# Stack transfers of one group from two queues, half of the values copied by ScalarE, output bias added at the end of the attention

## The chip, the cores and the metric

The kernel runs on one core of one Trainium2 chip. The metric is the device time in microseconds (us) of one execution. The core has five engines with an instruction stream each: TensorE (PE, with its weight loads as PEld), VectorE (DVE), ScalarE (ACT), GpSimd (POOL) and SyncE (SP), and 16 DMA engines that move data between HBM and SBUF for whichever engine issues a transfer. The engines order their work by semaphores.

## The reference, cut to what matters

Four layers work on one sequence of 1024 rows of 256 values. Each adds an attention and a feed-forward part to x:

```python
x = x + _L0_attn_ref(_layernorm(x), ...)   # 16 heads of 16, rotary, layernorm of q and k, causal
x = x + _L0_ffn_ref(_layernorm(x), W1, W2, W3)
x = x + _L1_attn_ref(_layernorm(x), ...)   # 16 heads of 16, causal, biases on Q, K, V and O
x = x + _L1_ffn_ref(_layernorm(x), ...)
x = x + _L2_attn_ref(...) ; x = x + _L2_ffn_ref(...)   # recurrence, mixture of experts
x = x + _L3_attn_ref(...) ; x = x + _L3_ffn_ref(...)
```

Only the attentions of layers 0 and 1 are touched. Both are of this kind (the biases are the point here):

```python
q, k = x @ Wq + bq, x @ Wk + bk            # layer 0: rotary and layernorm on both
v    = x @ Wv + bv
w    = softmax(where(causal, q @ k.T / sqrt(16), -inf))
out  = (w @ v).reshape(1024, 256) @ Wo + bo
```

## The kernel before

The kernel is a chain of stages. Each stage is one block of five instruction streams, and at the end of a block all engines meet: each drains its own work, and only then does any engine begin the next stage. After that meeting GpSimd also clears the semaphores of the stage.

For layers 0 and 1 the stages are: a norm (and in layer 0 the rotary stage), `split_stage`, `attention_stage`, `out_stage`, and then the feed-forward part, which begins with a norm of x.

**split_stage (line 413).** Queries and keys must enter the score products in more than bfloat16 precision. Eight units (two feature halves f, queries or keys w, two column halves c) are each taken from PSUM by ScalarE (line 464), cast to bfloat16 by VectorE (line 478), the remainder made by VectorE (line 482), its bfloat16 part made by ScalarE (line 458) and the third part by VectorE (line 474). SP writes the parts of each f and w to a scratch tensor in HBM (`write`, line 492, 768 KB each; there are four: queries and keys of the first half, then of the second). Then the parts are read back as stacks: `read_stack` (line 402) issues six transfers of 128 KB for one group of four heads and one of queries or keys, each to 16 partitions. All of this is one SP queue: write 0, write 1, wait for the first, read the queries' stack of group 0 (six transfers), wait for the second, read the keys' stack of group 0 (six transfers), write 2, write 3. TensorE also makes the values v, eight tiles of 128 rows by 256 (line 450, float32 in layer 0, three float32r products in layer 1), each into the PSUM bank of a unit that is done, and VectorE adds the bias as it copies them out (line 489), after its part of the eight units.

**attention_stage (line 649).** TensorE waits for all twelve transfers of group 0 (line 700) before its first score product. The scores are made twice: once for the row maxima (line 705, with the causal mask at line 708), reduced by VectorE (line 806), once transposed for the exponentials (line 729), which ScalarE takes (line 786). GpSimd zeroes the upper triangle of the diagonal tiles (line 795), TensorE sums probabilities times values (line 745). The order on TensorE is written out ahead by a small model (`order_of_products`, line 559). The negated maxima are split by VectorE (line 813 and on) and are put by SP under the queries' stack (`place`, line 836). SP reads groups 1 to 3 in this stage; `read_group(1)` (line 831) waits until the transfers of group 0 have landed, and `place(0)` stands behind it. VectorE's stream ends with the last maxima, before the stage ends.

**out_stage (line 855).** TensorE transposes the attention's result by tiles (line 882), VectorE divides by the sums (lines 940 and 942), TensorE transposes back (line 892) and ScalarE copies (line 931), TensorE multiplies by Wo (line 900), VectorE adds to x (line 947). VectorE's stream begins with one addition of the output bias to the whole of x, 2048 values per partition (line 951), and waits for it. In layer 0 TensorE first turns the weights of the next stage with eight float32 matrix products (line 911), which VectorE finishes in between (lines 961, 962); in layer 1 it does not.

Of the kernel before, what the change touches and what calls it, by code (L numbers as in the profile page):

```python
# [12 lines left out]
P = 128  # L13
N = 1024
D = 256
# [385 lines left out]

def read_stack(sp, m, g, w):

    for slot, part in enumerate(PARTS_OF[w]):
        src = m.scratch[w, part, g * GH * HD:(g + 1) * GH * HD, :].rearrange("(h d) n -> d h n", d=HD)
        sp.dma_start(m.stacks[w][slot:STK:NSLOT, g, :, :], src).then_inc(m.stacked, 16)


STACK_SIGNALS = 2 * NSLOT * 16


@stage
def split_stage(nc, own, m, tag, v_all, xs, ws, v_bias, w_ready, bias, scale=None, z=None):
# [10 lines left out]
    with ExitStack() as tmp:  # L424
        parts = m.parts.rearrange("p (w f i n) -> p w f i n", w=2, f=KD, i=3)
        whole, rest = (tmp.enter_context(nc.sbuf_tensor(tag + n, [P, 2, CH], F32)) for n in ("whole", "rest"))
        ps = tmp.enter_context(nc.psum_tensor(tag + "ps", [P, len(UNITS), CH], F32))
        block = tmp.enter_context(nc.Block())

        def part(u, i):  # L430
# [3 lines left out]
        @block.tensor  # L434
        def _(pe):
            pe.wait_ge(*w_ready)
            for u, (f, w, c) in enumerate(UNITS):
                if z is None:
                    for k, b, a, start, stop in products(len(xs)):
                        ins = pe.matmul(ps[:, u, :], ws[b][:, k, w * D + f * P:w * D + f * P + P],  # L440
                                        xs[a][:, k, c * CH:c * CH + CH], start=start, stop=stop)
                else:
                    for j in range(CH // P):
                        ins = pe.transpose(ps[:, u, j * P:j * P + P],
                                           z[:, c * (CH // P) + j, w * D + f * P:w * D + f * P + P], m.ident[:])
                ins.then_inc(full, 1)
            for t in range(T):
                pe.wait_ge(rest_s, t + 1)
                for k, b, a, start, stop in products(len(xs)):
                    ins = pe.matmul(ps[:, t, 0:D], xs[a][:, k, t * P:t * P + P], ws[b][:, k, 2 * D:3 * D],  # L450
                                    start=start, stop=stop)
                ins.then_inc(v_full, 1)

        @block.scalar
        def _(act):
# [4 lines left out]
            for u, (f, w, c) in enumerate(UNITS):  # L460
# [5 lines left out]
                if u > 0:  # L466
                    middle(u - 1)
            middle(len(UNITS) - 1)

        @block.vector  # L470
        def _(dve):
# [13 lines left out]
            third(len(UNITS) - 1)  # L485
            heads = lambda a: a.rearrange("p (g j d) -> p g j d", g=GROUPS, j=GH)
            for t in range(T):
                dve.wait_ge(v_full, t + 1)
                dve.tensor_tensor(v_all[:, :, t, :, 0:HD], heads(ps[:, t, 0:D]), heads(v_bias), ALU.add)

        @block.sync
        def _(sp):
# [10 lines left out]
            write(1)  # L503
            for w in range(2):
                sp.wait_ge(m.written[w], 16)
                read_stack(sp, m, 0, w)
            write(2)
            write(3)


# [137 lines left out]
@stage  # L648
def attention_stage(nc, ctx, m, tag, v_all, oT):

# [13 lines left out]
    with ExitStack() as tmp:  # L664
# [22 lines left out]
        def _(pe):  # L687
# [8 lines left out]
            def max_scores(i, n):  # L696
                p, t, j, heads, lo, width = MAXIMA[n]
                g, qc = PHASES[p]
                if qc == 0 and (n == 0 or MAXIMA[n - 1][0] < p):
                    pe.wait_ge(m.stacked, (g + 1) * STACK_SIGNALS)  # L700
                free(i)
# [97 lines left out]
        def _(dve):  # L799
# [23 lines left out]
            for i, (kind, n) in enumerate(ITEMS):  # L823
                if kind == "max":
                    maximum(i, n)
                    if n + 1 == MAXIMA_UP_TO[MAXIMA[n][0]]:
                        split_max(MAXIMA[n][0])

        @block.sync
        def _(sp):  # L830
            def read_group(g):
                sp.wait_ge(m.stacked, g * STACK_SIGNALS)
                for w in range(2):
# [20 lines left out]
@stage  # L854
def out_stage(nc, ctx, m, tag, w, w_ready, bias, oT=None, att=None, turned=None):

    names = ("_tr1", "_norm", "_tr2", "_aT", "_mm", "_res", "_rz", "_had_mm", "_had_b", "_had_v", "_biased")  # L860
    tr1, norm, tr2, aT_s, mm, res, rzs, had_mm, had_b, had_v, biased = (sem(nc, ctx, tag + x) for x in names)
    with ExitStack() as tmp:
# [71 lines left out]
        def _(dve):  # L934
# [13 lines left out]

            if bias is not None:
                b = bias.unsqueeze(1).to_broadcast([P, T, D])  # L950
                dve.tensor_tensor(m.x[:], m.x[:], b, ALU.add).then_inc(biased, 1)
                dve.wait_ge(biased, 1)
            def butterflies(level):
# [1133 lines left out]
def build(nc, ap, out):  # L2087

    with ExitStack() as ctx:
# [58 lines left out]
        def stack_buffers(stack, layer):  # L2148
# [3 lines left out]
            m.scratch = nc.dram_tensor("scratch" + layer, [2, 3, D, N], BF16, kind="Internal").ap()  # L2152
            m.stacked = ctx.enter_context(nc.semaphore("stacked" + layer))
            m.stacked_ones = ctx.enter_context(nc.semaphore("stacked_ones" + layer))
            m.written = [ctx.enter_context(nc.semaphore("written%s_%d" % (layer, n))) for n in range(2 * KD)]

        def attention(stack, layer, v_all, wa, ready, bias, turned=None):
            oT = sb("oT" + layer, [P, GROUPS, N], stack=stack)
            attention_stage(nc, ctx, m, "at" + layer, v_all, oT)
            out_stage(nc, ctx, m, "o" + layer, wa[:, :, 3 * D:4 * D], ready, bias, oT=oT, turned=turned)  # L2160

# [147 lines left out]
        with ExitStack() as last:  # L2309
# [8 lines left out]
            with ExitStack() as tmp:  # L2318
# [4 lines left out]
                single_key_stage(nc, ctx, m, wa3, (s["wa3"], 64), att, blocks)  # L2323
                out_stage(nc, ctx, m, "o3", wa3[:, :, 3 * D:4 * D], (s["wa3"], 64), None, att=att)

# [60 lines left out]
```

## Time and profile before

| | us |
|---|---|
| median of 3 runs | 967.69 |
| lowest and highest of them | 963.4, 969.59 |
| profiled execution | 962.79 |
| its span from first to last instruction | 961.0 |
| mean granted TensorE clock | 0.901 |

| engine | busy us | share of the span |
|---|---|---|
| TensorE | 797.6 | 83% |
| VectorE | 624.4 | 65% |
| ScalarE | 387.0 | 40% |
| GpSimd | 153.4 | 16% |

A row of the timeline gives the start in us, the time in us, the engine (PEld is TensorE's weight load, a q behind an engine's name is its queue of issues), the line, the operation with output and inputs by the program's names, how many instructions are merged in the row, and in brackets the idle time of the engine before it and what ended it. A stage of layer 0 and the same one of layer 1 have the same lines; their names differ (at0, at1; s0, s1; o0, o1).

### The profile page before, as it was taken

Reading aid. Unit: us, or ns where it says so; the run is one execution under the profiler, and the core shown is the slowest. Engines: PE = TensorE matmul, PEld = TensorE weight load, DVE = VectorE, ACT = ScalarE, POOL = GpSimd, SP = SyncE. Lnnn points to the kernel's source line nnn. Section 1 sums busy time; section 2 is a strip of 40 time slices with the busy share of each in tenths; the row PEclk is TensorE's granted clock in tenths of the full one; section 3 lists DMA queues with packets and bytes.
Section 4 is the critical chain, followed back from the end, with each engine's and each line's share of the span. In section 5 each row is a group of like instructions: output and inputs, shape, how many; then the busy total and the mean of one; then the engine's idle time right before and its main releaser. Section 6 shows DMA issues by size and latency. Waiting matters only on the chain. (4 is left out here: it accounts for less than half of the span.)

```text
span 961.0 us, 12407 instructions
## 1 busy us (share of the span) xinstructions
PE 797.6 (83%) x4306; PEld 513.8 (53%) x4306; DVE 624.4 (65%) x1318; ACT 387.0 (40%) x655; POOL 153.4 (16%) x208
## 2 busy tenths in 40 slices
PE   6256899987899678999986896669999999478796
PEld 5143344325688553334255786555556666266575
DVE  6887888808774689788346977452267771265764
ACT  3141457683521423666746432541122222043543
POOL 1800121120020001112210000105112221100143
PEclk9666899999899787999998997769999999888798
DMA  6227300000000472200007000993201110310000
GB/s 206 93 81 217 103 2 1 3 2 1 1 1 1 147 246 84 67 3 2 2 1 127 1 1 1 326 375 113 66 28 45 45 45 27 109 45 1 1 23 22
DMA packets 49554, 63.96 MB, mean 67 GB/s; under 512 B 12534, under 2 KB 34806, under 8 KB 49494
## 3 DMA queue, kind: packets, MB, share of 16 engines
q1 hardware_dynamic: 47622, 58.05, 19.7%
q0 software_dynamic: 1872, 5.13, 1.5%
q8 instruction: 35, 0.57, 0.3%
q14 instruction: 25, 0.20, 0.1%
HBM read 50.30 MB, written 15.51 MB: 68 GB/s over the span
## 5 line engine op out<-in xcount | busy, mean ns | idle before, releaser
L806 DVE TENSOR_REDUCE at1mx<-at1ps_s 128x1 f32<-128x512 f32 (+3 forms) x152 | 90.7, 655 | 17.5 <-PE at1ps_s L708 10.4
L806 DVE TENSOR_REDUCE at0mx<-at0ps_s 128x1 f32<-128x512 f32 (+3 forms) x152 | 90.7, 655 | 17.0 <-PE at0ps_s L708 10.0
L786 ACT ACTIVATE at1probs<-at1ps_e 128x1024 f32<-128x1024 f32 (+3 forms) x96 | 73.8, 809 | 45.9 <-PE at1ps_e L729 45.5
L786 ACT ACTIVATE at0probs<-at0ps_e 128x1024 f32<-128x1024 f32 (+3 forms) x96 | 73.8, 809 | 45.5 <-PE at0ps_e L729 45.2
L1070 PE MATMUL f2ps<-gu_raw,f2xT_b 128*128 x184 | 82.9, 593 | 1.0 <-ACT f2xT_b L1145 1.0
L1163 ACT ACTIVATE f2sg<-f2ps 128x512 f32<-128x512 f32 x31 | 18.5, 598 | 134.3 <-PE f2ps L1070 100.9
L705 PE MATMUL at0ps_s<-ks,qs 96*128 96x512 bf16 (+3 forms) x192 | 58.1, 364 | 6.8 <-DMA ks<-scratch 5.3
L705 PE MATMUL at1ps_s<-ks,qs 96*128 96x512 bf16 (+3 forms) x192 | 58.0, 363 | 6.0 <-DMA ks<-scratch 4.4
L1239 DVE TENSOR_TENSOR f2h<-f2sg,f2ps 128x512 f32<-128x512 f32 x31 | 21.3, 686 | 61.6 <-ACT f2sg L1163 42.1
L1070 PEld LDWEIGHTS f2ps<-gu_raw,f2xT_b 128*128 128x128 f32 x184 | 34.8, 190 | 35.5 <-issue 34.4
L729 PE MATMUL at1ps_e<-qs,ks 99*128 99x512 bf16 (+3 forms) x192 | 46.7, 339 | 4.1 <-ACT at1probs L786 2.3
L729 PE MATMUL at0ps_e<-qs,ks 99*128 99x512 bf16 (+3 forms) x192 | 46.7, 339 | 3.9 <-ACT at0probs L786 1.8
L1290 POOL DMA_INDIRECT rows_out<-xT,f2x_in x23 | 29.0, 1259 | 124.8 <-DVE xT L1227 124.8
L795 POOL TENSOR_SCALAR_AFFINE_SELECT at0probs<-at0probs 128x256 f32<-128x256 f32 x64 | 25.8, 409 | 143.0 <-ACT at0probs L786 142.5
L795 POOL TENSOR_SCALAR_AFFINE_SELECT at1probs<-at1probs 128x256 f32<-128x256 f32 x64 | 25.8, 409 | 140.7 <-ACT at1probs L786 140.2
L1098 PE MATMUL f2ps<-dn_raw,xT 128*128 x184 | 43.7, 380 | 1.1 <-DVE xT L1227 1.1
L745 PE MATMUL at0ps_v<-at0probs,v_all 128*32 128x512 f32 (+3 forms) x384 | 41.8, 498 | 0.1
L745 PE MATMUL at1ps_v<-at1probs,v_all 128*32 128x512 f32 (+3 forms) x384 | 41.8, 498 | 0.1
L705 PEld LDWEIGHTS at0ps_s<-ks,qs 96*128 96x128 bf16 x192 | 18.9, 104 | 43.0 <-DVE at0mx L806 28.3
L705 PEld LDWEIGHTS at1ps_s<-ks,qs 96*128 96x128 bf16 x192 | 18.9, 105 | 42.1 <-DVE at1mx L806 28.2
L1098 PEld LDWEIGHTS f2ps<-dn_raw,xT 128*128 128x128 f32 x184 | 33.2, 190 | 5.3 <-issue 1.7
L1708 PE MATMUL f1ps_o<-f1part_dn,f1hpart 128*128 128x256 f32 x192 | 27.7, 312 | 6.5 <-DVE f1hpart L1835 6.5
(400 smaller groups left out, 1772.1 us busy)
## 6 DMA issues: line engine op xcount, KB each, us to landing
gu_raw<-in_L_ffn_w_gate_up SPq DMA_DIRECT2D x8, 1024.0 KB, 12.4
scratch<-parts SPq DMA_DIRECT2D x8, 768.0 KB, 3.8
qs<-scratch SPq DMA_DIRECT2D x48, 128.0 KB, 2.8
ks<-scratch SPq DMA_DIRECT2D x48, 128.0 KB, 2.8
dn_raw<-in_L_ffn_w_down SPq DMA_DIRECT2D x8, 512.0 KB, 12.2
f2x_in<-slots_in SPq DMA_DIRECT2D x23, 129.0 KB, 2.0
slots_in<-in_c_empty SPq DMA_DIRECT2D x1, 2944.0 KB, 17.2
traw<-in_L_ffn_w_gate_up SPq DMA_DIRECT2D x1, 2048.0 KB, 11.6
```

Source lines behind the costliest of these rows:

```text
L705: ins = pe.matmul(ps_s[:, i % MAX_BANKS, a:a + width], qs[0:STK, g, j + h, qt * P:qt * P + P], ks[0:STK, g, j + h, lo:lo + width], start=T ...
L729: ins = pe.matmul(ps_e[:, v % SCORE_PAIRS, i, 0:n], ks[0:ROWS, g, j, kt * P:kt * P + P], qs[0:ROWS, g, j, lo:lo + n], start=True, stop=True)
L745: ins = pe.matmul(ps_v[32 * j:32 * j + 32, CH - n:CH], v_all[:, g, kt, j, :], probs[:, (s * GH + j) % PROBS, 0:n], start=(kt == 0), stop=( ...
L786: act.activation(probs[:, slots(v), 0:n], ps_e[:, v % SCORE_PAIRS, :, 0:n], ACT.Exp, scale=HD ** -0.5)\
L795: pool.affine_select(pair, pair, [[0, PAIR], [1, P]], ALU.is_ge, 0.0, base=0, channel_multiplier=-1)\
L806: dve.tensor_reduce(mx[:, p % 2, lo // CH, j:j + heads, t], rows_of, AX.X, ALU.max).then_inc(s_red, 1)
L1070: ins = pe.matmul(o, xT_b[:, a % 2, k, :], w, start=(k == 0), stop=(k == KD - 1))
L1098: ins = pe.matmul(ps[:, 6, 0:D], hT[:, b % 2, f, :], w, start=(f == 0), stop=(f == FT - 1))
L1163: act.activation(sg[:, u % 2, :], ps[:, u % 2, :], ACT.Silu).then_inc(sgs, 1)
L1239: dve.tensor_tensor(h[:, u % 2, :], sg[:, u % 2, :], ps[:, 2 + u % 2, :], ALU.mult).then_inc(hs, 1)
L1290: pool.indirect_dma_start(ys[:, :], bass.IndirectOffsetOnAxis(ap=dest, axis=0), y[:, b % YS, :], None)\
L1708: ins = pe.matmul(ps_o[:, c % 2, t, :], hpart[:, a, j, t * P:t * P + P], parts[1][wp][:, blk * 4 + j, :], start=(blk == 0 and j == 0 and t ...
```

## The change

It has three parts, each in layers 0 and 1.

1. In `split_stage` SP issues the six transfers of the queries' stack of group 0 and the first two of the keys'. GpSimd waits for the same write of the keys to scratch and issues the other four on its own queue, with a semaphore of their own, `stacked_by_pool`. TensorE waits for both counts before the first scores; `read_group(1)` on SP waits for SP's eight alone.
2. The values of tiles 4 to 7: TensorE adds the bias itself, as one more product of a row of ones with the bias row in float32, and ScalarE copies the tile from PSUM after its part of the units. VectorE keeps tiles 0 to 3 as they were.
3. The output bias is added to x as the last instruction of VectorE in `attention_stage`, no longer as the first of `out_stage`.

```diff
-def read_stack(sp, m, g, w):
-    for slot, part in enumerate(PARTS_OF[w]):
+def read_stack(eng, m, g, w, slots=range(NSLOT), signal=None):
+    for slot in slots:
+        part = PARTS_OF[w][slot]
         src = m.scratch[w, part, g * GH * HD:(g + 1) * GH * HD, :].rearrange("(h d) n -> d h n", d=HD)
-        sp.dma_start(m.stacks[w][slot:STK:NSLOT, g, :, :], src).then_inc(m.stacked, 16)
+        eng.dma_start(m.stacks[w][slot:STK:NSLOT, g, :, :], src).then_inc(m.stacked if signal is None else signal, 16)
 
 STACK_SIGNALS = 2 * NSLOT * 16
+BY_SP = 2
+
+def stacked_by_sp(g):
+    return (g + 1) * STACK_SIGNALS - 16 * (NSLOT - BY_SP)
...
                 for k, b, a, start, stop in products(len(xs)):
                     ins = pe.matmul(ps[:, t, 0:D], xs[a][:, k, t * P:t * P + P], ws[b][:, k, 2 * D:3 * D],
-                                    start=start, stop=stop)
+                                    start=start, stop=stop and t < T // 2)
+                if t >= T // 2:
+                    ins = pe.matmul(ps[:, t, 0:D], m.ones[0:1, :].to_broadcast([1, P]), v_bias[0:1, :],
+                                    start=False, stop=True)
                 ins.then_inc(v_full, 1)
...
             middle(len(UNITS) - 1)
+            for t in range(T // 2, T):
+                act.wait_ge(v_full, t + 1)
+                act.activation(v_all[:, :, t, :, 0:HD], heads(ps[:, t, 0:D]), ACT.Copy)
...
-            for t in range(T):
+            for t in range(T // 2):
                 dve.wait_ge(v_full, t + 1)
                 dve.tensor_tensor(v_all[:, :, t, :, 0:HD], heads(ps[:, t, 0:D]), heads(v_bias), ALU.add)
...
-            for w in range(2):
-                sp.wait_ge(m.written[w], 16)
-                read_stack(sp, m, 0, w)
+            sp.wait_ge(m.written[0], 16)
+            read_stack(sp, m, 0, 0)
+            sp.wait_ge(m.written[1], 16)
+            read_stack(sp, m, 0, 1, range(BY_SP))
             write(2)
             write(3)
+
+        @block.gpsimd
+        def _(pool):
+            pool.wait_ge(m.written[1], 16)
+            read_stack(pool, m, 0, 1, range(BY_SP, NSLOT), m.stacked_by_pool)
...
-                    pe.wait_ge(m.stacked, (g + 1) * STACK_SIGNALS)
+                    pe.wait_ge(m.stacked, stacked_by_sp(g))
+                    pe.wait_ge(m.stacked_by_pool, 16 * (NSLOT - BY_SP))
...
                     if n + 1 == MAXIMA_UP_TO[MAXIMA[n][0]]:
                         split_max(MAXIMA[n][0])
+            dve.tensor_tensor(m.x[:], m.x[:], out_bias.unsqueeze(1).to_broadcast([P, T, D]), ALU.add)
...
             def read_group(g):
-                sp.wait_ge(m.stacked, g * STACK_SIGNALS)
+                sp.wait_ge(m.stacked, stacked_by_sp(g - 1))
...
-            if bias is not None:
-                b = bias.unsqueeze(1).to_broadcast([P, T, D])
-                dve.tensor_tensor(m.x[:], m.x[:], b, ALU.add).then_inc(biased, 1)
-                dve.wait_ge(biased, 1)
```

## Rows read from the trace of the kernel before

**Rows 1.** Windows: length, busy us of PE, PEld, DVE, ACT, POOL, clock, DMA share, GB/s.

```profile
78.90:215.75 136.85, 128.53 (x904) 49.83 (x904) 98.28 (x196) 79.41 (x113) 25.76 (x64) 0.93 0.16 46
352.20:489.40 137.20, 128.56 (x904) 49.72 (x904) 98.25 (x196) 79.41 (x113) 25.76 (x64) 0.93 0.15 45
```

**Rows 2.** Timeline of SP's queue around the end of the split, layer 0.

```profile
68.08 0.36 SPq L497 DMA_DIRECT2D scratch<-parts  x1
...
73.10 3.78 SPq L406 DMA_DIRECT2D ks<-scratch  x6
...
76.29 0.59 SPq L406 DMA_DIRECT2D ks<-scratch  x1
...
78.86 5.03 SPq L406 DMA_DIRECT2D qs<-scratch  x6
...
87.92 3.05 SPq L841 DMA_DIRECT2D qs<-at0rows  x4
```

**Rows 3.** Issues to landing: second write, last keys' transfer, all of line 406 (min/median/max).

```profile
scratch<-parts SPq DMA_DIRECT2D x1, 768.0 KB, 3.7
...
ks<-scratch SPq DMA_DIRECT2D x1, 128.0 KB, 2.6
...
DMA to landing us min/median/max: 2.4/2.8/5.2
```

**Rows 4.** Source view of the split's block end: when it lets TensorE go.

```profile
L424 PEldq EVENT_SEMAPHORE  x2: 51/51/51, 78.4 to 351.5; - x2
```

**Rows 5.** Timeline of the other engines there, layer 0.

```profile
72.37 1.47 DVE L474 TENSOR_TENSOR parts<-s0rest,parts 128x512 bf16<-128x512 f32 x2
72.48 0.63 ACT L458 ACTIVATE parts<-s0rest 128x512 bf16<-128x512 f32 x1 [1.03 <-DVE s0rest L482]
...
73.75 2.73 DVE L489 TENSOR_TENSOR v_all<-s0ps,l0b 128x256 f32<-128x256 f32 x8
...
78.98 0.27 PE L705 MATMUL at0ps_s<-ks,qs 96*128 96x128 bf16 x1 [5.35 <-DMA ks<-scratch]
```

**Rows 6.** Source and timeline, later stage: GpSimd's transfers (min/median/max ns), VectorE beside them.

```profile
L1285 POOL DMA_INDIRECT slots_in<-xn,f2slot_i x16: 957/961/1174, 655.8 to 675.0; - x16
...
DMA to landing us min/median/max: 2.4/2.6/2.9
...
707.10 1.69 POOL L1290 DMA_INDIRECT rows_out<-xT,f2x_in  x1 [31.16 <-DVE xT L1227]
...
718.74 0.95 POOL L1290 DMA_INDIRECT rows_out<-xT,f2x_in  x1 [4.67 <-DVE xT L1227]
...
706.74 1.22 DVE L2071 TENSOR_TENSOR tern_b<-tern_a,tern_limit 128x1024 bf16<-128x1024 bf16 x1
```

**Rows 7.** Timeline where VectorE's stream ends in the attention of layer 0.

```profile
193.06 0.18 DVE L821 TENSOR_TENSOR at0mst<-at0rest,at0mst 128x16 bf16<-128x16 f32 x1
...
193.43 0.41 POOL L795 TENSOR_SCALAR_AFFINE_SELECT at0probs<-at0probs 128x256 f32<-128x256 f32 x1 [0.63 <-ACT at0probs L786]
...
195.85 1.07 PE L745 MATMUL at0ps_v<-at0probs,v_all 128*32 128x512 f32 x8
```

**Rows 8.** Timeline of the start of `out_stage`, layer 0 (first row) and layer 1.

```profile
220.52 0.26 DVE L940 RECIPROCAL o0rz<-o0ps 128x16 f32<-128x16 f32 x1 [2.17 <-PE o0ps L882]
...
489.67 2.29 DVE L951 TENSOR_TENSOR x<-x,l1b 128x2048 f32<-128x2048 f32 x1 [22.82 <-PEq L664]
...
492.77 0.44 PE L892 MATMUL o1ps<-ident,o1a_tm 128*128 128x128 f32 x2 [2.03 <-DVE o1a_tm L942]
...
495.34 0.42 DVE L947 TENSOR_TENSOR x<-o1ps,x 128x256 f32<-128x256 f32 x1 [0.94 <-PE o1ps L900]
...
498.05 0.43 DVE L947 TENSOR_TENSOR x<-o1ps,x 128x256 f32<-128x256 f32 x1 [1.14 <-PE o1ps L900]
...
499.57 0.42 DVE L947 TENSOR_TENSOR x<-o1ps,x 128x256 f32<-128x256 f32 x1 [0.37 <-PE o1ps L900]
```

**Rows 9.** Window of `out_stage` of layer 1, columns as in rows 1.

```profile
495.00:498.00 3.00, 3.00 (x13) 2.58 (x12) 1.10 (x3) 0.38 (x1) 0.00 (x0) 0.57 0.00 0
```

More of the change, by code:

```diff
@@ L428, in split_stage @@
         block = tmp.enter_context(nc.Block())
+        heads = lambda a: a.rearrange("p (g j d) -> p g j d", g=GROUPS, j=GH)
         def part(u, i):
@@ L485, in _ @@
             third(len(UNITS) - 1)
-            heads = lambda a: a.rearrange("p (g j d) -> p g j d", g=GROUPS, j=GH)
-            for t in range(T):
+            for t in range(T // 2):
                 dve.wait_ge(v_full, t + 1)
@@ L648, in attention_stage @@
 @stage
-def attention_stage(nc, ctx, m, tag, v_all, oT):
+def attention_stage(nc, ctx, m, tag, v_all, oT, out_bias):
     qs, ks = m.stacks
@@ L854, in out_stage @@
 @stage
-def out_stage(nc, ctx, m, tag, w, w_ready, bias, oT=None, att=None, turned=None):
-    names = ("_tr1", "_norm", "_tr2", "_aT", "_mm", "_res", "_rz", "_had_mm", "_had_b", "_had_v", "_biased")
-    tr1, norm, tr2, aT_s, mm, res, rzs, had_mm, had_b, had_v, biased = (sem(nc, ctx, tag + x) for x in names)
+def out_stage(nc, ctx, m, tag, w, w_ready, oT=None, att=None, turned=None):
+    names = ("_tr1", "_norm", "_tr2", "_aT", "_mm", "_res", "_rz", "_had_mm", "_had_b", "_had_v")
+    tr1, norm, tr2, aT_s, mm, res, rzs, had_mm, had_b, had_v = (sem(nc, ctx, tag + x) for x in names)
     with ExitStack() as tmp:
@@ L2153, in stack_buffers @@
             m.stacked = ctx.enter_context(nc.semaphore("stacked" + layer))
+            m.stacked_by_pool = ctx.enter_context(nc.semaphore("stacked_by_pool" + layer))
             m.stacked_ones = ctx.enter_context(nc.semaphore("stacked_ones" + layer))
@@ L2158, in attention @@
             oT = sb("oT" + layer, [P, GROUPS, N], stack=stack)
-            attention_stage(nc, ctx, m, "at" + layer, v_all, oT)
-            out_stage(nc, ctx, m, "o" + layer, wa[:, :, 3 * D:4 * D], ready, bias, oT=oT, turned=turned)
+            attention_stage(nc, ctx, m, "at" + layer, v_all, oT, bias)
+            out_stage(nc, ctx, m, "o" + layer, wa[:, :, 3 * D:4 * D], ready, oT=oT, turned=turned)
         with ExitStack() as ffn0:
@@ L2323, in build @@
                 single_key_stage(nc, ctx, m, wa3, (s["wa3"], 64), att, blocks)
-                out_stage(nc, ctx, m, "o3", wa3[:, :, 3 * D:4 * D], (s["wa3"], 64), None, att=att)
+                out_stage(nc, ctx, m, "o3", wa3[:, :, 3 * D:4 * D], (s["wa3"], 64), att=att)
             m.xp = x_parts(last, "x7")
```

## The prediction, made before the changed kernel was run

> **What bounds the kernel now.** I read the windows by stage first, then the timeline of each engine at the three seams that the change touches, and the chain of waits only to see that it lies in the last stage and says nothing of these. The stages stand one behind another with a meeting of all engines between them, so a stage that ends earlier moves all behind it, and the whole question is what each seam is worth. The attentions of layers 0 and 1 take 136.85 and 137.20 us with TensorE busy 128.5 us in each [rows 1]: TensorE, fed by VectorE's maxima and ScalarE's exponentials, bounds them. The change removes nothing inside this stretch. It can bring time only before the first score, and in the stage behind.
>
> First seam: TensorE's first score comes at 78.98 in layer 0, after 5.35 us idle, released by a transfer to the keys' stack [rows 5]. SP issued the last of these at 76.29 and it took 2.6 us to land [rows 2, 3]: 78.89. The block's end let TensorE go at 78.43 [rows 4], so the landing was last, by about 0.4 us. So both must move; whatever moves only the landing gains 0.4 us. SP is late at the block's end too, since it issues six keys' transfers in 3.78 us (0.63 each) from 73.10 [rows 2] and only then its two writes.
>
> Second seam: VectorE's stream ends at 193.24 in layer 0 [rows 7] and has nothing until the block ends; the row of layer 1's addition shows 22.82 us of idle time before it [rows 8]. Third seam: in layer 1's `out_stage` the addition runs from 489.67 to 491.96, and TensorE, idle for 2.03 us, goes on at 492.77 [rows 8].
>
> **Part 1, the four transfers on GpSimd.** The second write was issued at 68.08 and landed after 3.7 us [rows 2, 3]: 71.8. SP at that time still issues the queries' transfers, until 73.1, so GpSimd can begin 1.3 us before SP could, and beside it. SP: two keys' transfers at 73.10 and 73.73, the last landed at 73.73 + 2.6 = 76.3; then the two writes, at 0.6 each, done at 75.6. So SP's side could let the block end 2.4 us earlier and the scores begin about 2.4 us earlier (four issues of 0.63 = 2.5). GpSimd's side decides. No plain transfer from GpSimd is in the trace. Its price is bounded below by SP's issue, 0.63, and above by the indirect ones: 16 in 19.2 us from 655.8 to 675.0, 1.28 each, of which 0.96 is busy [rows 6]. A transfer of line 1285 lands 2.6 us after its start, as SP's do. With 0.63: last start 71.85 + 1.9 = 73.75, landed at 76.4, level with SP: gain 2.4. With 1.28: last start 75.7, landed 78.3: gain 0.6. The pieces are fewer than in an indirect transfer of 128 rows and no list is read, so I take between them, 1.1: last start 75.15.
>
> Two things work against it. SP's two writes of 768 KB now come at 74.4 and 75.0, with 1.5 MB in front of or beside GpSimd's last transfers; transfers of line 406 took up to 5.2 us when they ran beside writes [rows 3]. From a queue of its own GpSimd's share is not behind all of it, so I add 0.2 us, and keep 2.6 more as the upper end. And VectorE: one and the same GpSimd transfer takes 0.95 us alone and 1.69 when it starts at 707.10, inside a VectorE operation with two SBUF inputs that began at 706.74 [rows 6]. In the split VectorE runs two such operations from 72.37 to 73.84 [rows 5]; the third, at line 482, stands just before. I add 0.2 us, bounded by 0 and by 2.0 (the first transfer held from 71.85 to 73.84). So: landed at 75.15 + 2.6 + 0.4 = 78.15 instead of 78.86, gain 0.7 us in each layer, 1.4 together, with ends of a gain of 2.4 and a loss of 6 (start held to 73.84, then three times 1.99 and a landing after 5.2: 85.0).
>
> The Trainium skill (SBUF — State Buffer, section "The 'DVE blocks DMA' trap") says that only VectorE's fast copy modes keep GpSimd from writing descriptors, and infers that a two-input operation doesn't. The last cast of the split ends before 72.37, so by that rule the 0.2 us would be 0 and the gain 0.9 per layer; the 1.69 against 0.95 speaks the other way, though those transfers read a list too. The same skill (DMA: Bandwidth & Descriptors, section "Rules for kernel authors") says that a second queue saves issue time alone, not bandwidth; 128 KB per 0.63 us is what SP's issues allow here.
>
> Behind it: `read_group(1)` waits for SP's eight, landed at 76.3, and for the block's end, now set by GpSimd's last issue (about 76.2); it can start about 2 us before the 78.86 of before. So `place(0)`, at 87.92 in before behind its twelve transfers [rows 2], is not held up: it needs TensorE and VectorE, which move by 0.7 only. TensorE's second wait costs one semaphore check.
>
> **Part 2, the values.** VectorE's eight copies ran from 73.75 to 76.48 [rows 5], 0.34 each; with four it is done at 75.1. ScalarE's last part of the units ends at 73.11 [rows 5], then four copies of a kind that takes 0.4 to 0.6: done by 75.5. TensorE's four additional bias products lie in the 5.35 us in which it idles [rows 5]. Nothing of this ends last: SP did at 78.1 and GpSimd will at about 76.2. I cost the part at 0. If GpSimd were as quick as SP, VectorE's 76.48 would be what ends the block, so the part protects at most 1 us per layer.
>
> **Part 3, the output bias.** In layer 0 the addition in `out_stage` is free already: VectorE idles another 2.17 us behind it, until the transposes that stand behind TensorE's weight products [rows 8]. Gain 0. In layer 1 it is not: the first tile's transposes are half of TensorE's work from 489.67 to 492.77 - 2.03 = 490.74, so ready at 490.2, with the signal 490.4. Then VectorE could begin at 490.4 and not at 492.0: 1.6 us (bounds: 1.2 and 2.29, the whole addition).
>
> More may hang on that idle time. In the same stage the additions to x start at 495.34, 498.05, 499.57 [rows 8]: 2.71 us for a tile, then 1.52. In the window 495 to 498 TensorE is busy throughout, at a granted clock of 0.57 [rows 9], so mostly at 1.2 GHz; the stretch before it holds the idle 2.03 us. One slow tile costs 1.2 us, a half-slow one ahead of it some 0.5: 1.7. I take it as regained, since TensorE stays at work if it doesn't wait for the addition; the lower end is 0.
>
> The moved addition needs 2.29 us of VectorE at 193.27, in 22 us of idle time. But it has two SBUF inputs and GpSimd's triangle operations (0.41 us each, the first at 193.43) read and write SBUF. If it holds them as the transfer of rows 6 was held, two wait until 195.56 and end at 196.0 and 196.4; TensorE needs them at 195.85 [rows 7]. The delay is 0.1 to 0.5 us per layer; I take 0.3, so 0.6 together. The skill (same page, section "Who interferes with whom") says just that: such an operation and a GpSimd operation that reads SBUF exclude each other. Without it the sum is 0.6 better.
>
> **Sum.** -1.4 (part 1) - 1.6 - 1.7 (part 3) + 0.6 = -4.1 us. On the profiled execution of 962.79 us: 958.7. That execution lies below all three runs (963.4 the lowest); against their median of 967.69 the same difference gives 963.6.
>
> **Rivals.** (a) The clock in `out_stage` falls all the same, at another tile, because the block's end leaves TensorE idle anyway: -2.4, 965.3. For it: the clock's mean is 0.93 in the attentions too [rows 1], so it falls elsewhere in shorter waits; against: from 489.67 on the wait was the longest. (b) GpSimd's queue as quick as SP's: part 1 gives -4.8, the sum -7.5, 960.2. (c) The other side: GpSimd's issue is the new last one. Each transfer costs 1.99 (1.69 and the gap of 0.3) and starts at 72.4: last start 78.4, landed 81.0, a loss of 2.1 us per layer, and with a landing of 5.2, beside the two writes, 4.7. The latter gives +9.4 - 3.3 + 0.6 = +6.7: 974.4. It decides from the point where the four together land 0.7 + 2.0 us later than forecast. Against it: line 1285 keeps 1.28 sixteen times. (d) The change does nothing: GpSimd lands when SP did, the addition is given back: between -1 and +1, 967.7.
>
> **How the numbers follow.** Forecast 45%, (a) 22%, (b) 13%, (c) 8%, (d) 12%. The runs of before differ by 6 us among themselves, so a median can lie 2 to 3 us off on either side; (b) at 960.2 less 3 and (d) at 967.7 and a little more give 957.5 to 968.5, which leaves out (c) and a part of the edges. About 1% (9.7 us) is what a measurement of this kernel can tell. Even (b) stays short of that: faster 6%, slower 2% (the worst of (c)), within it 92%.
>
> **What would show it.** Right: GpSimd's four issues start near 71.9 (and 345 in layer 1) and take 1.0 to 1.3 each; the first score at 78.2 and 351.5; VectorE's addition at 193, triangle operations bunched behind it; layer 1's first reciprocal 0.7 us after the stage begins and no tile of 2.7 us. Wrong: issues of 2 us, first scores after 79, a clock below 1.0 in that stage, or an attention that is no longer 136.8 us.

## The result and the profile after

| | before, us | after, us |
|---|---|---|
| median of 20 runs | 968.27 | 965.8 |
| lowest and highest | 963.4, 971.04 | 961.36, 967.83 |
| profiled execution | 962.79 | 963.86 |
| its span | 961.0 | 962.1 |
| mean granted TensorE clock | 0.901 | 0.905 |

The ratio of after to before is 0.9974, with an interval of 0.9962 to 0.9986: the change takes 2.5 us (0.26%) off. 4.1 us were forecast.

The two profiled executions stand the other way round (+1.1 us of span), so they must be compared stage by stage. The marks are read from the timeline: "split" is the first unit that ScalarE takes in that stage, "score" TensorE's first score, "reciprocal" VectorE's first one in `out_stage`, "norm" VectorE's first row of the norm behind it.

| stretch, us | before | after | touched by |
|---|---|---|---|
| start to split, layer 0 | 59.4 | 60.5 | nothing |
| split to first score, layer 0 | 19.6 | 19.7 | parts 1, 2 |
| first score to first reciprocal, layer 0 | 141.5 | 142.3 | part 3 |
| from there to the split of layer 1 | 110.6 | 111.7 | nothing |
| split to first score, layer 1 | 21.1 | 20.5 | parts 1, 2 |
| first score to first reciprocal, layer 1 | 139.7 | 136.3 | part 3 |
| from there to the norm | 14.8 | 13.1 | part 3 |
| mixture of experts, a stage behind it | 210.8 | 213.7 | nothing |
| the rest | 243.4 | 244.2 | nothing |

Until the norm of layer 1 the changed kernel is 2.6 us ahead; behind it, in work that no part touches, it loses 3.7. The experts' stage took 212.8 to 215.5 us in the profiles of all other kernels here, so the 210.8 of before is a lucky one. Such a stage moves by several us between executions of equal work, and a single profile can't carry a sum of 4 us.

**The split's end.** Timeline of SP's queue, then of GpSimd, layer 0, kernel after. This split began 1.1 us later than that of before, so subtract 1.1 to compare with [rows 2]:

```profile
69.56 4.57 SPq L407 DMA_DIRECT2D qs<-scratch  x6
74.18 1.23 SPq L407 DMA_DIRECT2D ks<-scratch  x2
75.45 1.11 SPq L511 DMA_DIRECT2D scratch<-parts  x2
80.03 4.14 SPq L407 DMA_DIRECT2D qs<-scratch  x6
```

```profile
73.18 2.30 POOL L407 DMA_DIRECT2D ks<-scratch  x4 [26.24 <-DMA scratch<-parts]
```

GpSimd issues four transfers in 2.30 us, 0.58 each, no slower than SP. SP is done at 76.6, which is 75.5 in the time of before. But the transfers land late. DMA issues of 75.0 to 75.4, kernel after (median us from issue to landing last):

```profile
ks<-scratch SPq DMA_DIRECT2D x1, 128.0 KB, 4.9
ks<-scratch POOLq DMA_DIRECT2D x1, 128.0 KB, 4.6
```

GpSimd's last one was issued at 74.97, so it landed at 79.6, and SP's last one, issued at 74.81, at 79.7. Source view of the line of the block's end, kernel after (minimum, median and maximum ns, first and last start):

```profile
L431 POOLq DRAIN  x2: 5293/5390/5487, 74.5 to 348.9; - x2
...
L431 SPq DRAIN  x2: 122/122/122, 76.6 to 351.0; - x2
...
L431 PEldq EVENT_SEMAPHORE  x2: 51/51/51, 80.0 to 354.5; - x2
```

The same view of before has, for GpSimd:

```profile
L424 POOLq DRAIN  x2: 41/41/41, 59.0 to 329.0; - x2
```

GpSimd's drain lasts 5.3 us, until 0.2 us behind its last landing, and only then do the engines meet: 80.0, against 78.4 + 1.1 = 79.5 in [rows 4]. SP's drain takes 0.12 us with 1.5 MB of its writes in flight. TensorE's first score names the new releaser, the block's end, where [rows 5] named a transfer:

```profile
75.22 0.69 PE L462 MATMUL s0ps<-l0b,ones 1*128 1x256 f32 x2
80.23 0.26 PE L726 MATMUL at0ps_s<-ks,qs 96*128 96x128 bf16 x1 [4.32 <-PEq L431]
```

The first of these two rows is a bias product of part 2, 0.69 us for one tile, in idle time.

In layer 1 part 2 does more than the prediction, which read layer 0 alone, allowed for. TensorE makes the values there until the end of the stage, with a bias product every 1.53 us, and ScalarE's last copy waits for the last of them (timeline of ScalarE, kernel after):

```profile
353.18 0.38 ACT L483 ACTIVATE v_all<-s1ps 128x256 f32<-128x256 f32 x1 [1.15 <-PE s1ps L462]
```

ScalarE is done at 353.6 and SP at 351.1; the engines meet at 354.5. So in layer 1 ScalarE stands only 0.9 us in front of the block's end, and with part 2 in place no queue for the transfers, however quick, could have moved that end by more.

**VectorE's moved addition.** Timeline where VectorE's stream ends in layer 0, kernel after (compare [rows 7]):

```profile
195.00 2.28 DVE L849 TENSOR_TENSOR x<-x,l0b 128x2048 f32<-128x2048 f32 x1
...
195.27 4.02 POOL L816 TENSOR_SCALAR_AFFINE_SELECT at0probs<-at0probs 128x256 f32<-128x256 f32 x5 [0.63 <-ACT at0probs L807]
...
197.69 1.32 PE L766 MATMUL at0ps_v<-at0probs,v_all 128*32 128x512 f32 x8
```

The triangle operations, 0.41 us each and apart in [rows 7], are bunched behind the addition, and the products of values that read them take 1.32 us, not 1.07. The source view of the triangle operations, kernel after, has the one that was held (minimum, median and maximum ns):

```profile
L816 POOL TENSOR_SCALAR_AFFINE_SELECT at0probs<-at0probs x64: 404/408/2283, 95.5 to 216.3; 128x256 f32<-128x256 f32 x64
```

The longest of layer 1 takes 2280 ns. In the kernel before none takes more than 442.

**out_stage of layer 1.** Timeline, kernel after (compare [rows 8]):

```profile
490.42 1.07 PE L904 MATMUL o1ps<-ident,oT 128*128 128x128 f32 x8 [0.95 <-PEq L684]
491.08 0.26 DVE L962 RECIPROCAL o1rz<-o1ps 128x16 f32<-128x16 f32 x1 [21.55 <-PE o1ps L904]
...
491.86 0.44 PE L914 MATMUL o1ps<-ident,o1a_tm 128*128 128x128 f32 x2 [0.37 <-DVE o1a_tm L964]
...
493.94 0.42 DVE L969 TENSOR_TENSOR x<-o1ps,x 128x256 f32<-128x256 f32 x1 [0.46 <-PE o1ps L922]
...
495.46 0.42 DVE L969 TENSOR_TENSOR x<-o1ps,x 128x256 f32<-128x256 f32 x1 [0.37 <-PE o1ps L922]
...
496.98 0.42 DVE L969 TENSOR_TENSOR x<-o1ps,x 128x256 f32<-128x256 f32 x1 [0.37 <-PE o1ps L922]
```

Its window 493 to 496 (columns as in [rows 1]) has the clock at 1.00 where [rows 9] had 0.57:

```profile
493.00:496.00 3.00, 3.00 (x21) 2.70 (x21) 2.08 (x7) 0.75 (x2) 0.00 (x0) 1.00 0.00 0
```

The reciprocal starts 0.66 us behind the stage's first transposes, TensorE idles 0.37 us, not 2.03, and every tile is 1.52 us apart. From those transposes to the norm it takes 504.23 - 490.42 = 13.81 us, against 506.83 - 489.67 = 17.16 before.

### The profile page after: what moved, and what is told of

It is laid out like the page before. It is cut to its first block and busy times, and to the rows that moved or that the text cites. A ratio compares the mean times of both kernels' runs of the same rounds, so it can differ in the third digit from the quotient of the medians.

```text
span 962.1 us, 12434 instructions
## 1 busy us (share of the span) xinstructions
PE 800.7 (83%) x4322; PEld 514.8 (54%) x4322; DVE 621.5 (65%) x1310; ACT 389.6 (40%) x663; POOL 161.4 (17%) x216
## 3 DMA queue, kind: packets, MB, share of 16 engines
q1 hardware_dynamic: 46982, 57.00, 19.7%
## 5 line engine op out<-in xcount | busy, mean ns | idle before, releaser
L726 PEld LDWEIGHTS at1ps_s<-ks,qs 96*128 96x128 bf16 x192 | 18.4, 102 | 39.7 <-DVE at1mx L827 29.9
```

The lines of the kernel that those rows point to most:

```text
L726: ins = pe.matmul(ps_s[:, i % MAX_BANKS, a:a + width], qs[0:STK, g, j + h, qt * P:qt * P + P], ks[0:STK, g, j + h, lo:lo + width], start=T ...
```

## The experiments

The first question was which part brings the 2.5 us. Each part alone, then parts 2 and 3 together:

> The kernel before with part 3 alone: the output bias is added at the end of the attention, SP issues all twelve transfers, VectorE copies all values. Theory: out_stage of layer 1 is 3.3 us shorter (17.2 to 13.8 from TensorE's first transpose to the norm behind it), each attention 0.3 to 0.8 us longer from its first score to its end, because GpSimd's triangle operations wait for the long addition: in all -2 us, ratio 0.998. Rival (the addition costs nothing where it is now): -3.3 us, ratio 0.9965. Rival (all of the gain of the change comes from the values and the clock): -0.5 us or nothing.

Edit against before: the addition of `out_stage` removed, and behind the last `split_max`

```diff
+            dve.tensor_tensor(m.x[:], m.x[:], out_bias.unsqueeze(1).to_broadcast([P, T, D]), ALU.add)
```

Measured: 0.9967 (0.9951 to 0.9984), which is -3.2 us. (Gains in us are here and below the ratio times the time of before.) Part 3 alone brings as much as all three.

> The kernel before with part 1 alone: four of the keys' transfers from GpSimd's queue. Theory: GpSimd's drain at the block's end lasts until its own transfers have landed (5.3 us in the changed kernel), and the block's end, 0.4 us of meeting and 0.4 us to the first score stand behind it, so the first score comes 0.1 to 0.3 us later than before, in each layer: +0.3 us in all, ratio 1.0003, not told from 1. Rival (the queue brings what was forecast, and something else holds the changed kernel): first scores 0.7 us earlier, -1.4 us in all.

Edit: part 1 of the change, `v` and the addition as before. Measured: 0.9993 (0.9978 to 1.0008), -0.7 us and not to be told from nothing. Split to first score took 19.7 and 20.6 us, against 19.6 and 21.1. Its `out_stage` showed something else. The addition is still there, and yet no tile is slow (VectorE, layer 1, kernel with part 1 alone):

```profile
489.48 2.29 DVE L966 TENSOR_TENSOR x<-x,l1b 128x2048 f32<-128x2048 f32 x1 [22.82 <-PEq L678]
...
494.66 0.42 DVE L962 TENSOR_TENSOR x<-o1ps,x 128x256 f32<-128x256 f32 x1 [0.45 <-PE o1ps L915]
...
496.18 0.42 DVE L962 TENSOR_TENSOR x<-o1ps,x 128x256 f32<-128x256 f32 x1 [0.37 <-PE o1ps L915]
```

TensorE idled for the same 2.03 us as before, and in every window of 1 us from 8 us before the stage to 4 us into it it was as busy as in the kernel before, to within 0.02 us. Yet the granted clock stayed at 1.00 here, and there it fell to 0.50 behind these windows, for some 3 us. So that idle time doesn't always cost the clock behind it. From TensorE's first transposes to the norm the stage takes 15.47 us here, against 17.16 before and 13.81 with the addition moved: 1.66 us are the addition's, 1.69 the slow tile's.

> The kernel before with part 2 alone: bias of four value tiles by TensorE, copy by ScalarE. Theory: in layer 1 TensorE works 0.8 us longer per tile with a bias product (3 us in all), stands idle for 1 to 1.7 us and not 4.5 before the first score, and keeps its full clock, so the attention of layer 1 is 1 to 2 us shorter, at the same time of the first score: -1.5 us, ratio 0.9985. In layer 0 nothing. Rival (hidden, as forecast): 0 in both layers. Rival (the clock at that place was chance): the attention of layer 1 is 137.2 us in this run too.

Edit: part 2 alone, all twelve transfers on SP. Measured: 0.9988 (0.9975 to 1.0001), -1.2 us, with 19.7 and 20.7 us to the first scores: no gain beyond the interval. Its `out_stage` has the slow tile (14.8 us from the first reciprocal to the norm).

> The changed kernel without part 1: SP issues all twelve transfers again. Theory: its first scores come when they come in the changed kernel, within 0.3 us, so its time is the changed kernel's: ratio 0.9970 to the kernel before (bias alone 0.9967, values alone 0.9988, so between 0.9955 and 0.9975). Rival (part 1 brings 1.4 us as forecast): 0.9988 to 0.9990, that is slower than the changed kernel.

Edit against the changed kernel:

```diff
-BY_SP = 2
+BY_SP = NSLOT
...
-        @block.gpsimd
-        def _(pool):
-            pool.wait_ge(m.written[1], 16)
-            read_stack(pool, m, 0, 1, range(BY_SP, NSLOT), m.stacked_by_pool)
...
-                    pe.wait_ge(m.stacked_by_pool, 16 * (NSLOT - BY_SP))
```

Measured: 0.9969 (0.9952 to 0.9987), -3.0 us, with 19.8 and 20.6 us to the first scores. Taking part 1 out of the changed kernel loses nothing. Over nine profiles the two stretches to the first scores add up to 39.5 to 40.3 us in the three with part 1 as it stands, and to 39.7 to 40.7 in the six without it.

**Why part 1 brings nothing.** Two causes were in question: the drain, and landings made late by full DMA engines. For the drain, a transfer for which nobody waits was added to the kernel before, so that nothing but the drain can feel it:

> The kernel before, with one more transfer of 64 KB from SBUF to HBM, issued by GpSimd in the split when VectorE has copied the last value (76.5 in layer 0), and for which nobody waits. Theory (GpSimd's drain at the block's end waits for the landing of its own transfers): the drain ends about 3 us after the issue, at 79.6, the block's end moves from 78.4 to about 80 and the first score from 79.0 to 80.4, and likewise in layer 1; the first score then has the block's end as its releaser. Rival (the drain waits for the issue alone, or the 5.3 us in the changed kernel had another cause): the drain ends at about 77.5, and block's end and first score stay at 78.4 and 79.0 (times from the block's own start, which may shift by 1 us).

Edit against before, cut to the transfer:

```diff
+        @block.gpsimd
+        def _(pool):
+            pool.wait_ge(v_out, T)
+            pool.dma_start(m.extra, m.ident[:]).then_inc(m.extra_sent, 16)
```

(`v_out` counts VectorE's copies of the values.) Measured in one profiled execution of 969.69 us. Its source view of the block's end, then its timeline:

```profile
L424 POOLq DRAIN  x2: 2425/3438/4450, 77.0 to 353.3; - x2
...
L424 PEldq EVENT_SEMAPHORE  x2: 51/51/51, 81.6 to 355.9; - x2
```

```profile
77.01 0.78 POOL L513 DMA_DIRECT2D extra<-ident  x1 [30.95 <-DVEq L424]
...
81.87 0.26 PE L710 MATMUL at0ps_s<-ks,qs 96*128 96x128 bf16 x1 [8.03 <-PEq L424]
```

The drain grows from 0.04 to 4.45 us, the block ends at 81.6, and split to first score takes 22.2 us instead of 19.6. Nothing waited for the transfer itself. Its landings (DMA issues, layer 0, then layer 1, us last):

```profile
extra<-ident POOLq DMA_DIRECT2D x1, 64.0 KB, 4.3
extra<-ident POOLq DMA_DIRECT2D x1, 64.0 KB, 2.3
```

The two drains last 4.45 and 2.43 us from the issue, the two landings 4.3 and 2.3: GpSimd's drain waits for its own transfers to land.

Then the same four transfers from ScalarE's queue:

> The changed kernel with the four transfers issued by ScalarE instead of GpSimd, after its last part of the units and before its four value copies. Theory (what spoils part 1 is GpSimd's drain): ScalarE's drain, like SP's, doesn't wait for landings; the transfers start at 74.2 in the changed kernel's times, 0.6 each, the last landed by 79.0 and the block ended by 77.5 to 78, so the first score comes at about 79.0 and not 80.2, 1 us earlier in each layer: ratio to the kernel before 0.9955 (changed kernel: 0.9974). Rival (the two writes behind which they land are what holds the first score): landings after 79.5, no gain over the changed kernel.

Edit against the changed kernel, whose GpSimd block in the split is removed:

```diff
             middle(len(UNITS) - 1)
+            act.wait_ge(m.written[1], 16)
+            read_stack(act, m, 0, 1, range(BY_SP, NSLOT), m.stacked_by_pool)
```

Measured: 1.0001 (0.998 to 1.0023), 967.5 beside 967.74. Source view of the block's end and timeline of this kernel:

```profile
L431 PEldq EVENT_SEMAPHORE  x2: 51/51/51, 77.5 to 354.3; - x2
```

```profile
73.28 2.79 ACTq L407 DMA_DIRECT2D ks<-scratch  x4
...
80.66 0.27 PE L724 MATMUL at0ps_s<-ks,qs 96*128 96x128 bf16 x1 [5.56 <-DMA ks<-scratch]
```

The block ends at 77.5, and the first score still waits until 80.66, now for the landing. The last transfer was issued at 75.45 and took 5.1 us. So ScalarE's drain doesn't wait for its landings, and GpSimd's drain is only half of it; without it the landings end last. ScalarE's copies of the values come later too (76.1), and in layer 1, where ScalarE is done at 354.1, they set the block's end (354.3). The first scores come 20.4 and 21.9 us behind the split, against 19.7 and 20.7 in the kernel with part 3 alone: 2 us, which take most of the 3 that part 3, present here too, brings.

> As e6, and the late addition of the output bias made in eight pieces of 256 values instead of one of 2048. Theory (the long addition holds GpSimd's triangle operations, and these TensorE's values): the triangle operations wait no more than 0.4 us each, the first values product behind it takes 1.07 us and not 1.32, 0.3 us less per layer than e6, which the trace shows and the times do not. Rival (no lock between the two): triangle operations bunched as with the one long addition.

Edit: the one above, and the addition in eight pieces (below). Measured: 0.9996 (0.9977 to 1.0015); 21.2 and 22.0 us to the first scores. No better.

Are the landings late because of SP's two writes of 768 KB?

> The changed kernel with the last two writes to scratch (768 KB each) taken out of the split and issued in the attention behind read_group(1). Theory (the four transfers land 4.0 to 4.6 us after their issue because the two writes run beside them, and GpSimd's drain passes that on to the block's end): now they land after 2.6 to 3 us, GpSimd's drain takes some 3.5 us and not 5.4, and the first score comes 1.5 us earlier in each layer: 18.2 us after the first unit in layer 0 where the changed kernel has 19.7 and the kernel before 19.6. place(0) stands behind two more issues and may lose 0.5 of it. Time: ratio to the kernel before 0.9945 to 0.996. Rival (GpSimd's transfers land late for themselves, whatever runs beside them): landings stay at 4 us and the first score at 19.7.

Edit against the changed kernel:

```diff
             read_stack(sp, m, 0, 1, range(BY_SP))
-            write(2)
-            write(3)
```

with both writes issued by SP in the attention, between `read_group(1)` and `place(0)`. Measured: 0.9993 (0.9966 to 1.0021). The block's end, the DMA issues of 74.0 to 75.5, and the windows there (DMA share and GB/s last):

```profile
L431 POOLq DRAIN  x2: 4706/4855/5004, 74.6 to 352.1; - x2
```

```profile
ks<-scratch POOLq DMA_DIRECT2D x4, 128.0 KB, 3.8
```

```profile
76.00:77.00 1.00, 0.00 (x0) 0.00 (x0) 0.32 (x1) 0.00 (x0) 0.00 (x0) 0.53 0.99 240
77.00:78.00 1.00, 0.00 (x0) 0.00 (x0) 0.00 (x0) 0.00 (x0) 0.00 (x0) 0.50 0.98 240
```

With no write in flight GpSimd's landings still take 3.8 us (4.0 in the changed kernel) and SP's last 4.7 (4.9), and the DMA engines are full (0.98 and 0.99) at 240 GB/s. So the writes were not the main cause. What is left is that two queues' transfers are in flight together: SP's landed in 2.6 us where it issued alone [rows 3]. The 19.4 us to the first score are what the changed kernel's second profile has with the writes. And the writes cost something where they went. SP's queue, then TensorE, of this kernel:

```profile
87.43 1.13 SPq L867 DMA_DIRECT2D scratch<-parts  x2
88.96 4.06 SPq L861 DMA_DIRECT2D qs<-at0rows  x4
```

```profile
94.15 0.61 PE L748 MATMUL at0ps_e<-qs,ks 99*128 99x512 bf16 x1 [1.78 <-DMA qs<-at0rows]
```

`place(0)`, 3.05 us in [rows 2], takes 4.06 here and its rows arrive late; layer 0 takes 145.8 us from first score to first reciprocal, against 140.1 to 142.4 in the kernels that leave the writes in the split. Only a part of that is shown to be the writes': TensorE's waits for rows of `place` grew from 2.1 us in the changed kernel to 3.1. TensorE's busy time grew by 2.8 us, at a granted clock of 0.91 instead of 0.93, and such a stretch comes without late writes too (below); whether the late writes bring it on in layer 0, where both kernels that have them show it, is open. In layer 1, whose waits grew by 1.7, the stretch took 137.9 us, nothing unusual.

> As e7 (ScalarE's queue, late addition in eight pieces), with the last two writes moved as in e9. Theory: landings of the four take 2.6 to 3 us (5.2 in e6), and no drain waits for them: the first score comes 18.0 us after the first unit in layer 0 (20.5 in e6), so 2.5 us per layer less than e6 and e7, ratio to the kernel before 0.9945. It is level with e9 within 0.5 us per layer, since both then wait for the landings. Rival (the writes don't hold the landings): 20.5 to 21 us as in e6 and e7.

Edit: late writes, ScalarE's queue and eight pieces together. Measured: 0.9986 (0.9958 to 1.0015). The first score of layer 0 comes 19.0 us behind the split, the earliest of all runs, 0.6 better than before; layer 0's attention is again long (145.4), at a clock of 0.91.

**Does the lock cost anything, and how far can the result be trusted?** The changed kernel again, part 3 alone again, and part 3 with the addition cut:

> The changed kernel once more, for a comparison on the same chip: 0.9974 again, within 0.9962 to 0.9986, and a second trace. Theory: first score 19.7 us after the first unit in layer 0 and 20.5 to 20.8 in layer 1; landings of GpSimd's transfers 4 us; out_stage of layer 1 at 13.1 us. Where the profiled execution's stages that the change doesn't touch (12 us of difference at most among runs so far: the mixture of experts 210.8 or 213.7) fall is open.

Measured: 0.9998 (0.9971 to 1.0026), 966.03 beside 967.31. The first interval (0.9962 to 0.9986) and this one overlap; the gain of the change is at the edge of what such a comparison can see. Layer 1 took 140.2 us from first score to first reciprocal, not 136.3, and TensorE's granted clock there was 0.90, not 0.95.

> e1 once more on another occasion, to see whether its 0.9967 holds and for a second trace of out_stage. Theory: out_stage of layer 1 at 13.1 to 13.2 us from the first reciprocal to the norm (14.8 where the addition stands in it), ratio 0.9955 to 0.998. Rival (the slow tile there is chance and not due to the addition): out_stage at 14.8 us in this trace.

Measured: 0.9973 (0.9953 to 0.9993), -2.6 us.

> The kernel before with part 3 alone and the late addition in eight pieces. Theory: the gain of e1 (0.9967) and 0.3 us per layer beside it, since GpSimd's triangle operations are held for at most one piece of 0.42 us: 0.9955 to 0.997, and in the trace the first product of values behind the end of VectorE's stream takes 1.07 us, not 1.32. Rival (nothing of the 3.3 us is there, and e1 was a lucky draw): 0.999 and above.

Edit: part 3 alone, with its addition written as

```diff
+            for t in range(T):
+                dve.tensor_tensor(m.x[:, t, :], m.x[:, t, :], out_bias, ALU.add)
```

Measured: 0.9956 (0.9934 to 0.9978), 963.23 us in the median of 7 runs, so -4.3 us, the best of all kernels here. Timeline at the end of VectorE's stream in layer 0:

```profile
193.95 3.38 DVE L839 TENSOR_TENSOR x<-x,l0b 128x256 f32<-128x256 f32 x8
...
195.34 0.51 POOL L805 TENSOR_SCALAR_AFFINE_SELECT at0probs<-at0probs 128x256 f32<-128x256 f32 x1 [0.70 <-ACT at0probs L796]
...
196.18 0.55 POOL L805 TENSOR_SCALAR_AFFINE_SELECT at0probs<-at0probs 128x256 f32<-128x256 f32 x1 [0.33 <-ACT at0probs L796]
```

The triangle operations are apart again, at most 0.14 us longer than alone, and the products of values take 1.06 us. The pieces take 3.38 us of VectorE instead of 2.28, in its 22 idle ones. Between this kernel and the undivided addition on the same chip (963.23 and 964.14 us) the intervals overlap: that the hold is gone is shown, that the median is better for it is not.

## Why the prediction was right or wrong

**Part 1: wrong, forecast -1.4 us, measured 0.** Three of its steps failed.

1. *The issue of a plain GpSimd transfer, taken as 1.1 us.* It is 0.75 for the first and 0.51 to 0.57 for the others. The bound from the indirect transfers, to which I had gone near, was the wrong neighbour; SP's 0.63 was the right one. The start, forecast for 71.9, was at 73.18 - 1.1 = 72.1. Had this step alone been off, rival (b) would have come about in layer 0 (-2.4); in layer 1 ScalarE's copies left 0.9 at most. The 0.2 us for VectorE's operations with two SBUF inputs should have been 0: in layer 1 GpSimd's four transfers start at 347.57, beside the same operations, and take 0.51 each, the first too, so the 0.24 us more of layer 0's first one have another cause, which no run shows. That agrees with the inference of the Trainium skill that the prediction set aside, that such an operation doesn't delay GpSimd's transfers (SBUF — State Buffer; it stands in the section "Who interferes with whom").
2. *The landing, taken as 2.6 + 0.4 us.* It is 4.6 for the last transfer, and 4.9 for SP's. I had taken the landing time of one queue for two, and not asked whether the DMA engines were free. SP's two keys' transfers, forecast to have landed at 76.3, landed at 79.7 - 1.1 = 78.6 beside GpSimd's. Windows of before, then of after (DMA share and GB/s last):

```profile
74.00:75.00 1.00, 0.00 (x0) 0.00 (x0) 1.00 (x4) 0.00 (x0) 0.00 (x0) 1.00 0.73 246
...
76.00:77.00 1.00, 0.00 (x0) 0.00 (x0) 0.49 (x2) 0.00 (x0) 0.00 (x0) 1.00 0.65 201
```

```profile
75.00:76.00 1.00, 0.91 (x4) 0.29 (x2) 1.00 (x4) 0.06 (x2) 0.49 (x1) 1.00 1.07 334
...
77.00:78.00 1.00, 0.00 (x0) 0.00 (x0) 0.00 (x0) 0.00 (x0) 0.00 (x0) 1.00 0.87 250
```

   One queue of 128 KB transfers already kept the engines 0.65 to 0.73 busy, so a second could give at most a third to a half more, and it gave less. Three us of before with SP's queue alone, and three of the kernel with late writes, where two queues run and no write:

```profile
73.00:76.00 3.00, 0.64 (x3) 0.21 (x2) 2.90 (x9) 0.11 (x1) 0.00 (x0) 1.00 0.68 212
```

```profile
75.00:78.00 3.00, 0.47 (x2) 0.06 (x1) 1.32 (x4) 0.47 (x2) 0.56 (x2) 0.68 0.97 259
```

   That is 22% more bytes in the same time (259 and 212 GB/s), not the double rate that two queues at 0.51 and 0.63 us an issue ask for. The "128 KB per 0.63 us is what SP's issues allow" was true and not the limit. The Trainium skill (DMA: Bandwidth & Descriptors, section "Rules for kernel authors") says that spreading transfers over several issuing engines doesn't raise bandwidth and only saves issue time; the trace agrees in the main, with the 22% that the first queue had left free. The prediction named it and gave it no price.
3. *The block's end, set by GpSimd's last issue at 76.2.* The drain was left out: it waits for the landing, which moved the end to 80.0 - 1.1 = 78.9. Of the 0.7 us per layer that was forecast, the last landing, at 78.6 instead of 78.89, kept 0.3, and the first score, 0.5 us behind it instead of 0.1, gave 0.4 back.

That the quicker issues, the late landings and the drain add up to near nothing is chance. "First scores after 79" stood in the prediction as a sign of wrong, and it is what was seen (80.23 - 1.1 = 79.1).

**Part 2: right at 0 in time, wrong on layer 1.** In layer 0 nothing moved (19.7 us in the kernel with part 2 alone). In layer 1 "nothing of this ends last" holds by 0.9 us only, and part 2 protects nothing: VectorE, whose copies it shortens, was done there at 349.6 in the kernel before, and SP at 351.3, and ScalarE now comes after all but GpSimd. Layer 1 has 20.5 us to the first score instead of 21.1, where the kernels with part 3 alone have 20.7 and 20.0, and its attention 136.3 instead of 139.7, of which 1.6 is the addition. In the changed kernel's second profile it took 140.2. TensorE's granted clock over the attention was 0.95 in the first, 0.93 in [rows 1]:

```profile
354.40:490.15 135.75, 126.51 (x904) 48.37 (x904) 100.40 (x197) 79.17 (x113) 27.56 (x64) 0.95 0.15 44
```

So that gain is of the execution, not of the kernel, as far as these profiles tell.

**Part 3: the 1.6 right, the 1.7 not always there.** The first reciprocal came 0.66 us behind the stage's start (forecast 0.7), and the stage became 3.35 us shorter between the two profiles (forecast 3.3). But the 1.7 us of the slow tile come back only where the tile was slow before. Of the four profiles with the addition in `out_stage`, three have it (before, part 2 alone, the idle transfer: 14.8 us from the first reciprocal to the norm) and one doesn't (part 1 alone: 13.1). Of the ten profiles with the addition moved, that of after among them, none has it (13.1). So the idle 2.03 us make the slow tile likely, and the term should have been 1.7 times a share, perhaps three quarters (an estimate from four profiles). Rival (a), where the clock falls all the same, didn't come.

**The lock: right.** Forecast +0.3 per layer. The products of values start 2.69 us behind the start of the addition, 2.79 behind VectorE's last split as in [rows 7] (195.85 - 193.06), and take 0.25 longer: +0.25. A triangle operation of 0.41 us took 2.28, so it was held for about 1.9, and with the addition in pieces none was held for more than 0.14. The Trainium skill (SBUF — State Buffer, section "Who interferes with whom") has the rule that a VectorE instruction with two SBUF inputs and a GpSimd one that reads SBUF exclude each other; the trace agrees.

**The sum.** With what was measured: 0 for part 1, 0 for part 2, -1.6 and about -1.3 for part 3, +0.5 for the lock, -2.4 in all. The change measures -2.5, and part 3 alone -3.2 and -2.6. Rival (a)'s sum of -2.4 is nearest to the 2.5 by luck, since it kept part 1's gain and gave up the clock's, and the opposite happened. In its mechanism (d) came nearest: it was right on part 1 and wrong on the addition, whose gain stayed. (c) named the right place, GpSimd's side as the new last one, with the wrong mechanism, slow issues. The forecast of 963.6 was 2.2 us too low: 1.6 are the difference of 4.1 and 2.5, about part 1's 1.4, and 0.6 is the kernel before, whose median was 968.27 and not 967.69. The range held the time.

**What stays open.** Whether part 1 costs up to 1 us or nothing: the ratios are 0.9974 and 0.9998 with it, 0.9967, 0.9969 and 0.9973 without. Whether part 2 is worth a fraction of a us in layer 1, either way. Why two queues raise the bytes per us by only a fifth. What decides in an execution whether the tile behind the idle 2.03 us is slow.

## What to carry to other kernels

Before work is given to a second queue, read the DMA share in the windows where the first one runs: at 0.7 there is 40% to gain at best, whatever the issues take, and here it was 22%. Never leave a GpSimd transfer in flight across a meeting of the engines, since its drain holds all of them until it has landed (5.3 us here); SP's and ScalarE's queues didn't. Two layers with the same lines can have different last engines at the same seam: look at both. What was worth most here is the plain thing: an instruction that stands first in a stage, depends on nothing in it and holds up TensorE belongs at the end of the stage before; in pieces it also doesn't hold GpSimd, though no gain in time from the pieces is shown.

## What was not expected of the hardware

- GpSimd's drain at the end of a block takes 4.7 to 5.6 us with its own four transfers in flight (four profiles) and 0.04 without; one idle transfer of 64 KB gives 4.45 and 2.43 us. SP's takes 0.12 to 0.37 us, with its transfers in flight too.
- GpSimd issues a plain transfer of 128 KB to 16 partitions in 0.51 us, SP in 0.62, ScalarE in 0.70.
- Such transfers fill the DMA engines (share 0.98) at 240 GB/s, and the landing of the last ones goes from 2.6 us to between 3.8 and 5.8 when two queues issue them.
- A stage of equal work moves by several us between executions, 210.8 to 215.5 for the experts. In the attentions it goes with the granted clock: from the first score to the next stage they take 135.6 to 136.5 us in the profiles where the clock over them is 0.95 or 0.96, and 139.5 to 141.6 where it is 0.90 or 0.91.
